# A stack of four graph layers on one core: forward attention in halves of its columns, handed over through PSUM, with fewer weights ahead and later fetches

## What was changed

Forward attention goes through each phase in two halves of the columns, all 50 tiles of one half first. ScalarE writes the exponential and the square to PSUM in parts of 800 columns, one buffer of each; VectorE multiplies from there. All squares are made by ScalarE. The sums need four banks instead of eight, and a read of cells brings half the columns of two tiles. UMLP's VectorE operations take operands from PSUM where they can, its square moves to ScalarE, and a copy becomes a second multiplication. Back attention gets 13 tiles of 50 made ahead instead of 17. UMLP's ends go from block 22 to block 38 of the puts, dh1's fetches begin at block 44 instead of 26, and the gradient's products that need only dh1 go ahead of the ends of dsum. What follows from these in names and counts is left out of the diff.

```diff
-        BEFORE = range(0, NT, 3)
+        BEFORE = range(0, NT, 4)
...
+        TANH_F, EXP_F, SLOPE_F = TANH[0:2], EXPO[0:3], [EXPO[3], TANH[2], TANH[3]]
+        NEW_EXP, NEW_SQUARE = ps[:, 2048:2048 + 800], ps[:, 3072:3072 + 800]
...
+        def forward(phase):
+            for h in range(2):
+                for t in range(NT):
+                    yield (2 * phase + h) * NT + t, h, t
+
+        def forward_act(act, own):
+            for phase in range(2):
+                act.wait_ge(S[f"other{phase}"], 16)
+                act.wait_ge(S["fm_taken"], STEP[f"attend{phase}0"])
+                for n, h, t in forward(phase):
+                    tanh = TANH_F[n % 2]
+                    act.activation(groups_of(tanh), piece_of(OTHER[phase], h), ACT.Tanh, bias=own[:, t:t + 1])
+                    act.drain()
+                    for g in range(2):
+                        i, part_of = 2 * n + g, tanh[:, 800 * g:800 * g + 800]
+                        act.wait_ge(S["weighed"], max(0, 2 * i - 1))
+                        act.activation(NEW_EXP, part_of, ACT.Exp, scale=0.5, bias=half[:]).then_inc(S["weights_made"], 1)
+                        act.wait_ge(S["weighed"], 2 * i)
+                        act.activation(NEW_SQUARE, part_of, ACT.Square).then_inc(S["weights_made"], 1)
+
+        def forward_dve(dve, phase):
+            for n, h, t in forward(phase):
+                p, before = HALVES["attend"][n // 2]
+                if n % 2 == 0:
+                    dve.wait_ge(S[f"part{p}"], 32 * (before + 1))
+                if n >= 3:
+                    dve.wait_ge(S["weights_used"], n - 2)
+                for g in range(2):
+                    i, at = 2 * n + g, slice(800 * g, 800 * g + 800)
+                    cells_at = slice(QUARTER * (n % 2) + 800 * g, QUARTER * (n % 2) + 800 * g + 800)
+                    dve.wait_ge(S["weights_made"], 2 * i + 1)
+                    dve.tensor_tensor(EXP_F[n % 3][:, at], NEW_EXP, PART[p][:, cells_at], ALU.mult).then_inc(S["weighed"], 1)
+                    dve.drain()
+                    if g == 1 and n % 2 == 1:
+                        dve.sem_inc(S[f"part_done{p}"], 1)
+                    dve.wait_ge(S["weights_made"], 2 * i + 2)
+                    dve.scalar_tensor_tensor(SLOPE_F[n % 3][:, at], NEW_SQUARE, -1.0, EXP_F[n % 3][:, at], ALU.add,
+                                             ALU.mult).then_inc(S["weighed"], 1)
+                if t == NT - 1:
+                    dve.wait_ge(S["weights_used"], n + 1)
+                    for kind in range(2):
+                        for c in range(2):
+                            to = slice(800 * h + 400 * c, 800 * h + 400 * c + 400)
+                            dve.tensor_copy(NUM[phase][kind][:, to], bank[2 * kind + c][:, 0:400]).then_inc(S["sums_taken"], 1)
+
+        def forward_pe(pe, own, phase):
+            for n, h, t in forward(phase):
+                if t == 0:
+                    pe.wait_ge(S["sums_taken"], 4 * (n // NT))
+                pe.wait_ge(S["weighed"], 4 * n + 4)
+                for kind, moving in enumerate((EXP_F[n % 3], SLOPE_F[n % 3])):
+                    for c in range(2):
+                        for g in range(2):
+                            at = 800 * g + 400 * c
+                            last = pe.matmul(bank[2 * kind + c][64 * g:64 * g + 33, 0:400], own[:, t, :], moving[:, at:at + 400],
+                                             start=t == 0, stop=t == NT - 1, skip_group_check=True)
+                last.then_inc(S["weights_used"], 1)
...
         def halves_sp(sp):
             for k in range(2 * NT):
                 b, n = HALVES["attend"][k]
-                phase, t = k // NT, k % NT
+                phase, h, t = k // NT, k // (NT // 2) % 2, 2 * (k % (NT // 2))
                 if n:
                     sp.wait_ge(S[f"part_done{b}"], n)
-                sp.dma_start(PART[b], cells("c")[:, t, phase * HALF:(phase + 1) * HALF], max_dma_last_dim=1600).then_inc(S[f"part{b}"], 16)
+                source = cells("c")[:, t:t + 2, phase * HALF:(phase + 1) * HALF].rearrange("p t (g h c) -> p t g h c", g=2, h=2)
+                for i in range(2):
+                    to = PART[b][:, QUARTER * i:QUARTER * (i + 1)].rearrange("p (g c) -> p g c", g=2)
+                    sp.dma_start(to, source[:, i, :, h, :]).then_inc(S[f"part{b}"], 16)
...
-                weigh_dve(dve, "attend", phase)
-                numerators_dve(dve, "attend", phase, NUM[phase])
+                forward_dve(dve, phase)
...
+            down = weights[:, WAT["U1"][0]:WAT["U1"][0] + P]
+            dve.tensor_scalar(down, down, -1.0, None, ALU.mult)
...
             for k in range(2 * IT):
                 b = k % 2
                 slope, hb, dr = rows(UG2[b], 64), rows(UHB, 64), rows(UDR[b], 64)
-                dve.wait_ge(S["umlp_tanh"], UG * (k + 1))
-                dve.scalar_tensor_tensor(slope, rows(UT, 64), -1.0, rows(UT, 64), ALU.mult, ALU.mult)
                 for u in range(UG):
                     t = slice(8 * u, 8 * u + 8)
                     dve.wait_ge(S["umlp_relu"], UG * k + u + 1)
-                    dve.scalar_tensor_tensor(hb[:, t, :], turned(UM[b], 64)[:, t, :], 0.0, turned(UXP[b], 64)[:, t, :], ALU.is_gt,
+                    dve.scalar_tensor_tensor(hb[:, t, :], psO[u % 2].rearrange("p (j f) -> p j f", f=64), 0.0, turned(UXP[b], 64)[:, t, :], ALU.is_gt,
                                              ALU.mult).then_inc(S["umlp_slope"], 1)
                 dve.drain()
...
                 if k + 1 < 2 * IT:
@@ -1746,15 +1809,15 @@
                 for u in range(UG):
                     t = slice(8 * u, 8 * u + 8)
                     dve.wait_ge(S["umlp_down"], UG * k + u + 1)
+                    dve.wait_ge(S["umlp_relu"], UG * k + u + 1)
                     if u == 0:
                         dve.wait_ge(S[f"d_kept{b}"], CREDIT + 16 * (k // 2))
-                    last = dve.scalar_tensor_tensor(dr[:, t, :], slope[:, t, :], 1.0, DTURN[u % 2].rearrange("p (j f) -> p j f", f=64),
-                                                    ALU.add, ALU.mult)
+                    for to in (dr, turned(UM[b], 64, 64)):
+                        last = dve.scalar_tensor_tensor(to[:, t, :], slope[:, t, :], -1.0, DTURN[u % 2].rearrange("p (j f) -> p j f", f=64),
+                                                        ALU.add, ALU.mult)
                     last.then_inc(S["umlp_taken"], 1)
                 dve.drain()
                 dve.sem_inc(S[f"free{b}"], 1)
-                dve.tensor_copy(turned(UM[b], 64, 64), dr)
-                dve.drain()
                 scan(dve, MASKS[b], UM[b], P, carry, wide=16, goes_on=firsts[b][:]).then_inc(S["scanned"], 1)
                 dve.drain()
...
             ends_dve(dve, "dsum", 64, bank[3])
+            await_dense(dve, "dh1")
+            for k in range(4):
+                dve.tensor_copy(DH_FM[:, 400 * k:400 * k + 400], bank[4 + k][:, 0:400])
+            ready(dve, "dh_made")
             await_ends(dve, "dsum")
             ready(dve, "dd_made")
             for k in range(7):
                 dve.wait_ge(S["fm_made"], STEP["DD"] + k + 1)
-                to, got = by_feature_of(DFM2, k, 4)
+                to, got = by_feature_of(DFM2, k, 4, 4)
                 dve.tensor_copy(to, got).then_inc(S["fm_taken"], 1)
-            await_dense(dve, "dh1")
-            for k in range(4):
-                dve.tensor_copy(DH_FM[:, 400 * k:400 * k + 400], bank[4 + k][:, 0:400])
-            ready(dve, "dh_made")
...
-            def up_act(k):
+            def tanh_act(k):
                 for u in range(UG):
                     act.wait_ge(S["umlp_pre"], UG * k + u + 1)
                     piece = UT[:, 512 * u:512 * (u + 1)]
                     act.activation(piece, piece, ACT.Tanh).then_inc(S["umlp_tanh"], 1)
-                for u in range(UG):
+                act.drain()
+                act.activation(UG2[k % 2], UT, ACT.Square)
+
+            def up_act(k, groups):
+                for u in groups:
                     act.wait_ge(S["umlp_turned"], 2 * UG * k + u + 1)
                     act.copy(packT[u % 2][:], psT[u % 2]).then_inc(S["umlp_turned_copied"], 1)
                     act.wait_ge(S["umlp_up"], UG * k + u + 1)
...
-            up_act(0)
+            tanh_act(0)
+            up_act(0, range(UG))
...
                 if k + 1 < 2 * IT:
-                    up_act(k + 1)
+                    tanh_act(k + 1)
+                    up_act(k + 1, range(2))
                 act.wait_ge(S["umlp_taken"], UG * (k + 1))
                 act.dma_start(by_edge(DE)[:, step(k), :], rows(UDR[b], 64)).then_inc(S[f"d_kept{b}"], 16)
                 if k + 2 < 2 * IT:
                     source_act(k + 2)
+                if k + 1 < 2 * IT:
+                    up_act(k + 1, range(2, UG))
...
             ends_pe(pe, "dsum", OD, 64, bank[3])
+            await_made(pe, "dh_made")
```

(96 more changed lines are left out.)

## What the kernel has to compute

```python
def get_H(xx):
    z = xx @ W_fc.T
    e = sigmoid(concat([z[src], z[dst]], -1) @ W_attn.T)
    w = exp(e - segment_max(e, dst)[dst])
    h = segment_sum(w / segment_sum(w, dst)[dst] * z[src], dst)     # attention
    h1 = segment_sum((h @ W_encK.T + b_encK)[src], dst)             # hsum
    K = mlp3(h1, K_w0, ..., K_b2)
    ue = (h @ W_p1.T + b_p1)[src] + (h @ W_p2.T + b_p2)[dst]
    U = mlp3(ue, U_w0, ..., U_b2)                                   # UMLP, by edge
    return sum(segment_sum(K[src] * U, dst))

x0 = x  + attention_layer(relu(layernorm(x)))
x1 = x0 + five_gcn_layers(relu(layernorm(x0)))
g  = grad(get_H)(relu(layernorm(x1)))
x2 = x1 + g @ J.T - g @ D.T
x3 = x2 + mean_layer(relu(layernorm(x2)))
```

## Baseline

| what | before |
| --- | --- |
| median of 3 runs | 10304.8 us (10297.77 to 10306.28) |
| profiled execution / its span | 10297.93 us / 10296.1 us |
| busy: GpSimd, TensorE, VectorE, ScalarE | 6482.1, 4987.9, 4607.3, 2835.4 us |
| t puts, L459 cells_t x832 | mean 1301 ns |
| c puts, L459 cells_c x832 | mean 983 ns |
| xd puts, L459 xd x832 | mean 990 ns |
| UMLP's fetches, L456 t_a x832 | mean 1142 ns |

### Profiler output for the unedited kernel

One profiled execution on the slowest core, in us unless ns is written; L12 is line 12 of the kernel. 1 busy time (PEld: TensorE's weight loads), 2 busy tenths in 40 slices (PEclk: granted clock), 3 DMA queues, 4 the chain that ended last, 5 costly groups with the idle time before them and its releaser, 6 DMA issues. The chain is left out here.

```text
span 10296.1 us, 89257 instructions
## 1 busy us (share of the span) xinstructions
PE 4987.9 (48%) x33607; PEld 2478.4 (24%) x33607; DVE 4607.3 (45%) x6086; ACT 2835.4 (28%) x2203; POOL 6482.1 (63%) x6251
## 2 busy tenths in 40 slices
PE   1000039992467777752666653344330044239955
PEld 0000028882122222210222211333320021023322
DVE  5678777771000010001999400677764310448920
ACT  0111100000000000000999400555556400449910
POOL 4777767776777737777888777787777477310000
PEclk5555555555679999875999776666665566569977
DMA  5666559999999999993555694455569879849978
GB/s 182 224 221 221 183 86 353 350 348 351 405 380 416 383 401 386 385 416 140 200 181 193 225 385 175 166 183 181 175 216 382 302 272 361 315 165 363 364 316 356
DMA packets 987471, 2910.75 MB, mean 283 GB/s; under 512 B 198168, under 2 KB 547467, under 8 KB 936824
## 3 DMA queue, kind: packets, MB, share of 16 engines
q1 hardware_dynamic: 753570, 2579.72, 65.5%
q0 software_dynamic: 213744, 171.38, 6.7%
q10 hardware_dynamic: 19814, 155.07, 3.9%
HBM read 2027.96 MB, written 877.74 MB: 282 GB/s over the span
## 5 line engine op out<-in xcount | busy, mean ns | idle before, releaser
L650 PE MATMUL ps<-arena 128*32 128x400 f32 (+2 forms) x12200 | 2079.0, 695 | 1511.0 <-DMA arena<-cells_w 808.5
L827 PE MATMUL ps<-arena 128*33 128x400 f32 x6400 | 1158.2, 514 | 475.6 <-DVE arena L820 467.8
L650 PEld LDWEIGHTS ps<-arena 128*32 128x32 f32 (+1 forms) x12200 | 629.1, 150 | 2954.2 <-issue 1420.0
L459 POOL DMA_INDIRECT cells_t<-arena x832 | 1082.8, 1301 | 294.8 <-issue 294.5
L456 POOL DMA_INDIRECT arena<-t_a,arena x832 | 950.0, 1142 | 253.5 <-issue 253.5
L459 POOL DMA_INDIRECT cells_c<-arena x832 | 817.8, 983 | 422.1 <-issue 291.2
L459 POOL DMA_INDIRECT cells_w<-arena x832 | 812.3, 976 | 303.1 <-issue 303.1
L459 POOL DMA_INDIRECT sorted<-arena x832 | 809.1, 972 | 301.8 <-issue 301.8
L459 POOL DMA_INDIRECT xd<-arena x832 | 823.4, 990 | 257.1 <-issue 253.3
L456 POOL DMA_INDIRECT arena<-t_kv,idx x832 | 817.1, 982 | 257.9 <-issue 253.3
L668 DVE COPY carry<-ps 64x128 f32<-64x128 f32 (+1 forms) x5 | 1.5, 295 | 1849.4 <-PE ps L650 1849.4
(11 more groups left out here) (526 smaller groups left out, 8233.0 us busy)
## 6 DMA issues: line engine op xcount, KB each, us to landing
arena<-cells_w SPq DMA_DIRECT2D x250, 3200.0 KB
arena<-cells_c SPq DMA_DIRECT2D x100, 3200.0 KB
cells_w<-arena SPq DMA_DIRECT2D x50, 3200.0 KB, 21.4
cells_c<-arena SPq DMA_DIRECT2D x50, 3200.0 KB
cells_t<-arena SPq DMA_DIRECT2D x50, 3200.0 KB
arena<-cells_c SPq DMA_DIRECT2D x100, 1600.0 KB
arena<-cells_t SPq DMA_DIRECT2D x100, 1600.0 KB
arena<-cells_t SPq DMA_DIRECT2D x50, 3200.0 KB
```

Source lines behind the costliest of these rows:

```text
L459: return pool.indirect_dma_start(table, bass.IndirectOffsetOnAxis(ap=index, axis=0), source, None)
L650: mm = pe.matmul(bank[base + k][g * f:(g + 1) * f, 0:m], rows_of, tile[:, g * width + at:g * width + at + m], start=first, stop=last, skip ...
L827: last = pe.matmul(bank[4 * kind + 2 * h + c][64 * g:64 * g + 33, 0:400], own[:, t, :], moving[:, at:at + 400], start=t == 0, stop=t == NT ...
```

## Measured

Change in run time: +1.7%.

The changed kernel takes 10476.9 us (median of 8 runs, 10471.56 to 10485.59) against 10305.5 us for the kernel before beside it: a ratio of 1.0169, interval 1.0158 to 1.018. It is slower by about 171 us. The profiled execution took 10472.25 us, its span is 10470.4.

What follows compares the result with a forecast made beforehand. Up to the start of back attention GpSimd was taken as the bound. The terms +110 -85 -103 +100 +55 gave about +75 us, 10380 us, range 10250 to 10480; chances: faster 0.26, same 0.12, slower 0.62.

Steps and rivals of the forecast that it cites:

- the faster t puts: In forward attention: the PSUM hand-over takes about 235 us from the t puts, yet UMLP's fetches start later.
- the size of the delay behind forward attention: Between forward attention and UMLP: fetches start some 100 us later, entered as +110 in the sum.
- The chain of one piece: In forward attention: single PSUM buffers make five operations follow one another, 5.5 us a piece instead of 4.4.
- not by 220: Forward attention's lengthening: the slower piece times 200 pieces, 220 us more, for which hsum, K products and later fetches wait.
- The 50 us that hsum was to give back: In hsum, after forward attention: running without puts beside it may give 50 us back.
- GpSimd's wait of 103.5 us for UMLP's ends: In the middle of the puts: this GpSimd wait goes, -103 us in the sum.
- the 85 us that were forecast: In UMLP's row fetches: a lighter VectorE wins about 85 us, -85 in the sum.
- the competition of dh1: At dsum: dh1's 160 MB, starting at the 44th block after most puts, compete with it, 100 us exposed.
- The 55 us forecast for back attention: In back attention: 148 pieces weighed instead of 132, ScalarE already 515 of 550 us busy, about 55 us more.

## Review

### Why the direction was right and the size wrong

Main cause. The kernel lost time in forward attention and in dsum (the sums over edges that GpSimd waits for behind its xd puts), and the gains elsewhere paid for only one of the two. Forward attention took 1157 us instead of 879 (from the first read of cells to the last slope), and 180 us of it reached the end. With the old forward attention put back and all the rest changed, the kernel took 10287.7 us, 0.9997 of the kernel before instead of 1.0169. So without its longer forward attention the kernel loses nothing: what dsum costs is paid by the gains. About half of the 278 us comes from the hand-over: exponential and square went through one PSUM buffer each, so that ScalarE and VectorE took turns. With two buffers for the exponential and the square left in SBUF, a piece (one tile, 1600 columns) fell from 5.60 to 4.92 us, forward attention to 1014 us and the ratio to 1.0032, some 141 us less for the whole kernel. The rest, 135 us, is ScalarE's own work, 5.1 us a piece instead of 4.4 by the times of its instructions (all squares, and two half instructions in place of one): with the two buffers it was busy 812.75 of 850 us. No run took that part away.

Point by point:

- That the faster t puts would not pay was right. A put fell from 1428 to 968 ns within forward attention, and all 832 took 1084 us instead of 1377, 293 us less. But GpSimd then stood 115.0 us for the addresses of UMLP's ends and 360.0 us for the K products, which its work for UMLP needs; both hang on forward attention and not on the puts. Before, the two ways were almost balanced: the K products were done at 6307 us and GpSimd came to use them at 6397. Only those 90 us of slack could hide a longer forward attention. With the two buffers the puts were slow again, 1224 ns, and the kernel was faster all the same.
- The first step that failed is the size of the delay behind forward attention, "some 100 us", +110 in the sum: it measured 180. The chain of one piece (tanh, half exponential, half product, half slope, last square) was right in kind and nearly in size, 5.5 us against 5.60. But the whole of forward attention became longer by 278 us and not by 220: 200 pieces make 1120 us, and the first read and the seams between halves and phases, by difference, the other 37. The 50 us that hsum was to give back without puts beside it did not come: from its first read to its last product it took 455 us after and 447 before. And of the 170 us that these two figures leave, the forecast counted 110 and gave no reason for the difference. In the traces the K products were done 269 us later, of which the slack covered 90.
- That GpSimd's wait of 103.5 us for UMLP's ends, in the middle of the xd puts, would go was right: 4.4 us are left, and the puts are shorter by 102.
- The fetches of UMLP gained more than the 85 us that were forecast: 141.5. A fetch costs 972 ns instead of 1142. With the old forward attention and the new UMLP it was 972 too, with the old UMLP and the late timing 1143, so the gain comes with the new UMLP. Whether fewer VectorE operations or the operands in PSUM bring it was not tried. UMLP itself became slower: from one write of its results (d_edges) to the next it took 49.8 us instead of 44.3. That did not reach the end, since ahead, which follows it, was done at 8376 us and GpSimd came to the ends at 8446. Why the step is longer was not tried.
- The second step that failed, by a little the most mis-sized, is the competition of dh1 (50 reads of the t cells, 160 MB) with dsum, "by estimate 100 us of it exposed", an estimate without a working. dsum's wait grew from 199.8 to 405.6 us, and the reordered gradient behind it gave 32 back: 174 us exposed. dh1's tiles now move while dsum loads its rows: the DMA engines are busy all the time at 430 GB/s, and ScalarE's copies wait 204.1 us for the loads instead of 5.5. With dh1's transfers cut to 1 per cent of their bytes GpSimd waited 202.3 us for dsum. UMLP's ends and dh1's fetches at their later places alone, put into the kernel before, cost 0.79%: they save one wait of 103 us and lengthen another by 210.
- The 55 us forecast for back attention, with fewer weights made ahead, were 62, and ScalarE was its busiest engine: 575.68 of 610 us. But as a cause of the result they fall away: with 17 tiles ahead again the ratio was 1.0167 instead of 1.0169, since ahead then ended too late for the puts, which waited 54.5 us.

So each mechanism but hsum's gain was there, and the sum, +75 us forecast against +171 measured, failed in two of its terms: the start of the fetches (+110 against +180) and dsum (+100 against +174), 144 us in all, of which the better fetches took back some 56. Either of the two large losses is enough to turn the result: without the forward's the kernel breaks even with the one before, and without dh1's bytes beside dsum it was at 0.9952, though that leaves work out which has to be done somewhere.

The Trainium skill (SBUF — State Buffer, section "Who interferes with whom") says that a VectorE operation with two SBUF inputs contends with a GpSimd instruction that reads SBUF, and that one with at most one SBUF input does not, outside the two-port modes. The traces agree as to when an indirect put is slow: in the changed kernel, whose products and slopes take one operand from PSUM, all 582 puts from 5000 to 5760 us took 0.96 to 0.98 us; with the square left in SBUF two that began beside slopes with both operands there took 1.34 and 1.68. That a shared port is the reason, no run here shows.

### What to carry to other kernels

Faster work on one engine is worth only its lead over the other inputs of what comes next; here 293 us of faster puts ended in a wait of 360 us for products that the slower hand-over had delayed. When two engines hand over through a single buffer, add up the turns of both, not the busier one's work; a second buffer for one of the two operands, with the other left in SBUF, took 12 per cent off a piece. Before moving a stream of transfers to a later place, see whether the stage there has idle DMA engines: 160 MB that GpSimd hardly noticed beside its puts (16.5 us of waits there) cost 206 us beside dsum.

### What was not expected of the hardware

An indirect put that starts within a VectorE operation with both operands in SBUF is delayed by much of what is left of it: in the kernel with two buffers the put at 5600.32 us, 0.83 us ahead of that operation's end, took 1.68 us, the one at 5603.57, 0.50 us ahead, 1.34 us, against 0.96 alone. In the kernel before it is the same beside products and slopes: of the puts from 5000 to 5760 us, 381 started within such an operation, and all of them ended 0.84 to 0.86 us after its end. hsum's 50 reads of 3.3 MB ran no faster without puts beside them (455 us to the last product, against 447), so the small puts had taken no bandwidth from them that counts; dh1's reads of the same size took half of dsum's pace (GpSimd waited 405.6 us for it, and 202.3 with 1 per cent of their bytes).
